# A mixture-of-experts layer's small slots: plain float32 first layer, second weight buffer, and another order of loads

## The chip, the cores and the metric

The kernel runs on one core of a Trainium2 chip. The metric is the device time of one execution in microseconds (us); three executions of the kernel before stand behind its median.

The engines go by the names of the profile: PE is TensorE (PEld its weight loads), DVE VectorE, ACT ScalarE, POOL GpSimd, SP SyncE, which here only issues DMAs.

## The reference, cut to what matters

```python
xn = _layernorm(x)                                    # x: 1 x 4096 x 256, float32
x = x + _L0_attn_ref(xn, ...) + _L0_ffn_ref(xn, ...)  # chunked attention, 16 small experts
xn = _layernorm(x)
x = x + _L1_attn_ref(xn, ...) + _L1_ffn_ref(xn, ...)  # mixture of scans, routed experts

def _L1_ffn_ref(x, gate_w, gate_b, expert_bias, w1, b1, w2, b2):
    gate_logits = jnp.einsum('bsd,ed->bse', x, gate_w) + gate_b + expert_bias
    top_idx = jnp.argmax(gate_logits, axis=-1)
    out = jnp.zeros_like(x)
    for e in range(8):
        mask = (top_idx == e)[..., None].astype(x.dtype)
        h = jax.nn.relu(jnp.einsum('bsd,df->bsf', x, w1[e]) + b1[e])   # 256 -> 1024
        y = jnp.einsum('bsf,fd->bsd', h, w2[e]) + b2[e]                # 1024 -> 256
        out = out + mask * y
    return out
```

The change is in `_L1_ffn_ref` alone.

## The kernel before

The program has five stages in time: the first layer over 8 groups of 512 tokens (to about 530 us), scan steps of groups 0 to 3 with the routing of tokens to experts beside them (to 666 us), the routed experts (666 to 920 us), the scans of groups 4 to 7 (to 1055 us) and a tail.

**Routed experts.** Each token goes to one expert. Its row is scattered into blocks of 128 rows that all belong to one expert, and the blocks are worked off in 23 slots: 16 big ones of 256 rows (two blocks, W = 256) and 7 small ones of 128 rows (W = 128). `ROUND = 3`: a round is big, big, small (k = 0, 1, 2), round r has slots 3r to 3r + 2, the last round only its two big ones. Which expert a slot has is known on the chip alone: SP reads the number from the table `slot_e` into a register (`expert`, line 1200) and takes weights, `b1` and `b2` from there. Round 0 and the last are written out, rounds 1 to 6 are a loop.

**A slot on PE** (`slot`, line 1342): layer 1, with the weights standing in the array and the slot's rows moving (8 x 2 products of 128x128 with W columns, in four quarters q), then the transposes of the next slot's rows (`rows_T`), then layer 2 (lines 1365 to 1373, 24 matmuls for a block). Every product is made of three matmuls of a split value: each float32 operand is split into a high part in the format fp32r and a low part, and high x high, high x low and low x high are added up (`mm3`, lines 376 to 378). In other places the kernel makes a plain float32 product with one `pe.matmul` call: at line 1076 it is 8 of them in each of the 8 groups, 128x128 with 128 columns. The trace has two records for each.

**What the other engines do for a slot n.** ACT: high part of the second half of `w2` (`w2_half`, line 1418), for each quarter of layer 1 the relu into `t32` (line 1436) and its high part `eT_h` (line 1444), between them the high parts of the two halves of the next slot's `w1` (`w1_half`, line 1411), the next slot's rows `sT_h` (line 1423), and the first half of the next `w2`. DVE makes each low part behind it (lines 1703, 1708, 1714, 1720) and adds `b2` to the output of the slot before (`rows_out`, line 1729). In round 0 DVE also makes pieces of the mixture's weights (`mixture_pieces`).

**Loads.** SP issues a slot's DMAs one behind the other (`slot`, line 1240), and waits in that order too: the store of the output before, `b2`, the second half of the next `w2`, the rows of the slot after next, the next `b1`, both halves of the `w1` of the slot after next, the first half of its `w2`. `raw1` and `raw2` are single buffers for the raw weights; a half of 512 KB is loaded again when DVE has made its low part. So each slot loads 2 MB of weights.

## Time and profile before

| | us |
|---|---|
| median of 3 executions | 1064.11 (1063.23 to 1064.56) |
| profiled execution | 1067.93 |
| its span, first to last instruction | 1066.2 |
| PE busy in the span | 1040.6 (98%) |
| ACT, DVE busy | 639.0, 772.7 |
| granted TensorE clock, mean | 0.993 |

The span is one execution seen by the profiler; around it lie 1.7 us. PE's busy time counts a matmul from its start to its modelled end, and matmuls overlap: what one costs is read from the distance of starts.

### The profile page before, as it was taken

How to read it: one execution, taken by the hardware profiler on the slowest of the kernel's cores; microseconds unless marked ns; L12 is line 12 of the kernel's file. 1: busy time of each engine (PE TensorE's matmuls, PEld its weight loads, DVE VectorE, ACT ScalarE, POOL GpSimd, SP SyncE). 2: the span in 40 equal slices, each digit the busy share in tenths (PEclk: the TensorE clock that was granted, in tenths of full speed). 3: DMA queues.
4: the chain of work that ended last, by engine and by line, in shares of the span. 5: the costliest groups of instructions: out<-in, count | busy, mean ns of one | idle time of the engine just before them, and what ended most of it. 6: DMA issues, size and time to landing. Idle time of an engine off the chain costs nothing. (4 is left out here: it accounts for less than half of the span.)

```text
span 1066.2 us, 20295 instructions
## 1 busy us (share of the span) xinstructions
PE 1040.6 (98%) x6692; PEld 934.5 (88%) x6692; DVE 772.7 (72%) x1284; ACT 639.0 (60%) x1152; POOL 368.1 (35%) x306
## 2 busy tenths in 40 slices
PE   6999999999999999999999999899999999999996
PEld 5898888989889898888877888899999999988885
DVE  4875756656574666757769789887778787588888
ACT  4554444444444454545555657789888989566664
POOL 2454453444435344452552882000000000164451
PEclk9999999999999999999999999899999999999998
DMA  5206111020111201413246366578777878332324
GB/s 160 90 32 221 41 40 59 4 88 6 39 59 39 98 0 60 160 60 139 81 161 256 113 228 231 163 231 271 239 259 238 269 243 259 125 119 99 107 70 138
DMA packets 75280, 141.10 MB, mean 132 GB/s; under 512 B 10336, under 2 KB 42976, under 8 KB 74208
## 3 DMA queue, kind: packets, MB, share of 16 engines
q1 hardware_dynamic: 65872, 126.94, 35.5%
q0 software_dynamic: 3072, 8.39, 2.3%
q10 hardware_dynamic: 6288, 5.16, 1.4%
q8 instruction: 26, 0.43, 0.2%
q14 instruction: 22, 0.18, 0.1%
HBM read 101.87 MB, written 38.60 MB: 132 GB/s over the span
## 5 line engine op out<-in xcount | busy, mean ns | idle before, releaser
L719 POOL TENSOR_TENSOR acc<-acc,ytmp 128x512 f32<-128x512 f32 x120 | 156.6, 1305 | 248.4 <-ACT ytmp L810 229.6
L1398 ACT ACTIVATE act_o<-ps,scan_bias 128x512 f32<-128x512 f32 x192 | 129.8, 688 | 102.5 <-PE ps L378 81.0
L810 ACT ACTIVATE ytmp<-ps,sel 128x256 f32<-128x256 f32 x256 | 107.6, 472 | 99.7 <-PE ps L1027 99.1
L876 DVE SCALAR_TENSOR_TENSOR hT_l<-ps,hT_h 128x512 fp32r<-128x512 f32 x128 | 87.7, 685 | 106.5 <-ACT hT_h L773 106.4
L1025 PE MATMUL ps<-vals_h,hT_h 128*128 128x256 f32 x512 | 145.2, 284 | 0.8 <-DVE hT_l L876 0.7
L1026 PE MATMUL ps<-vals_l,hT_h 128*128 128x256 f32 x512 | 143.6, 281 | 0.0
L1027 PE MATMUL ps<-vals_h,hT_l 128*128 128x256 f32 x512 | 143.5, 280 | 0.0
L773 ACT ACTIVATE hT_h<-ps 128x512 fp32r<-128x512 f32 x128 | 76.5, 598 | 96.7 <-PE ps L378 96.5
L1535 POOL DMA_INDIRECT y_b<-y_d,pos_i x20 | 25.3, 1266 | 298.3 <-DMA y_d<-y_sb 276.7
L912 DVE SCALAR_TENSOR_TENSOR acc<-ps,sel,acc 128x256 f32<-128x256 f32 x240 | 103.9, 474 | 3.0 <-PE ps L1027 2.9
L376 PE MATMUL ps<-xT_h,keys_h 128*128 128x512 f32 x256 | 104.8, 409 | 0.7 <-DVE xT_l L417 0.7
L1657 DVE TENSOR_TENSOR_SCAN h_b<-a_b,hstate,xs_b 128x512 f32<-128x512 f32 x64 | 91.3, 1426 | 18.4 <-ACT a_b L1403 12.5
L1025 PEld LDWEIGHTS ps<-vals_h,hT_h 128*128 128x128 f32 x512 | 96.3, 188 | 9.2 <-issue 2.5
L376 PE MATMUL ps<-sT_h,w_h 128*128 128x256 f32 (+1 forms) x368 | 102.4, 278 | 1.2 <-DVE w_l L1703 1.2
L378 PE MATMUL ps<-sT_h,w_l 128*128 128x256 f32 (+1 forms) x368 | 102.6, 279 | 0.0
L377 PE MATMUL ps<-sT_l,w_h 128*128 128x256 f32 (+1 forms) x368 | 102.6, 279 | 0.0
L378 PE MATMUL ps<-xT_h,keys_l 128*128 128x512 f32 x256 | 101.1, 395 | 0.0
L377 PE MATMUL ps<-xT_l,keys_h 128*128 128x512 f32 x256 | 101.0, 395 | 0.0
L1026 PEld LDWEIGHTS ps<-vals_l,hT_h 128*128 128x128 f32 x512 | 96.2, 188 | 4.4
L1027 PEld LDWEIGHTS ps<-vals_h,hT_l 128*128 128x128 f32 x512 | 96.9, 189 | 0.0
L1371 PE MATMUL ps<-w_h,eT_h 128*128 128x256 f32 x312 | 90.3, 289 | 2.9 <-DVE eT_l L1720 2.9
L1372 PE MATMUL ps<-w_l,eT_h 128*128 128x256 f32 x312 | 88.3, 283 | 0.0
(223 smaller groups left out, 2824.2 us busy)
## 6 DMA issues: line engine op xcount, KB each, us to landing
raw<-w SPq DMA_DIRECT2D x92, 512.0 KB, 4.4
x1T<-xT_d SPq DMA_DIRECT2D x16, 512.0 KB
comb_b<-comb_d SPq DMA_DIRECT2D x8, 1024.0 KB
xs_d<-zeros ACTq DMA_DIRECT2D x1, 4992.0 KB, 18.6
x_in<-x SPq DMA_DIRECT2D x8, 512.0 KB, 4.1
x_d<-x SPq DMA_DIRECT2D x8, 512.0 KB, 4.6
xn_d<-xn SPq DMA_DIRECT2D x8, 512.0 KB, 2.7
xT_d<-nT_h SPq DMA_DIRECT2D x8, 512.0 KB, 2.6
```

Of the source, the lines that this page charges most:

```text
L376: pe.matmul(dst, wh, xh, start=start, stop=False)
L377: pe.matmul(dst, wh, xl, start=False, stop=False)
L378: return pe.matmul(dst, wl, xh, start=False, stop=stop)
L719: pool.tensor_tensor(dst[:, 2:4, :], acc[:, 2:4, :], ytmp[:, k % 2, :, :], ALU.add).then_inc(acc23, 1)
L810: act.activation(ytmp[:, k % 2, j - 2, :], yb(k, j), ACT.Copy, scale=sel[:, j, k:k + 1]).then_inc(y_23, 1)
L912: dve.scalar_tensor_tensor(out=dst[:, j, :], in0=yb(k, j), scalar=sel[:, j, k:k + 1], in1=acc[:, j, :], op0=ALU.mult, op1=ALU.add).then_in ...
L1025: pe.matmul(yb(k, j), hT_h[:, k % 2, s], vals_h[:, k, :], start=True, stop=False)
L1026: pe.matmul(yb(k, j), hT_h[:, k % 2, s], vals_l[:, k, :], start=False, stop=False)
L1027: last_mm = pe.matmul(yb(k, j), hT_l[:, k % 2, s], vals_h[:, k, :], start=False, stop=True)
L1371: pe.matmul(dst, eT_h[:, j, t], w2_h[:, j, :], start=j == 0, stop=False)
L1398: act.activation(act_o[:, i % 2, w, :], ps[:, 3 * (i % 2) + w, :], func, bias=scan_bias[:, w, i:i + 1]).then_inc(act_g, 1)
L1657: dve.tensor_tensor_scan(h_b[:, i % 2, :], a_b[:, i % 2, :], xs_b[:, i % 2, :], hstate[:, i:i + 1], ALU.mult, ALU.add).then_inc(scan_ok, 1)
```

## The change

In a small slot, layer 1 takes the raw float32 `w1` and unsplit rows: one plain `pe.matmul` in place of the three of `mm3`. For that a small slot has a weight buffer of its own, `w1_small` (8 KB a partition, loaded once a round by SP in slot k = 0), and its rows stand in `sT_small`, written by ACT alone. ACT and DVE split `w1` only for big slots (`bigs` counts them), so the calls of `w1_half` fall away in small slots and a big slot splits the `w1` of the next big one. The relu, its split and layer 2 of a small slot stay as they are. SP issues the second half of `w2` ahead of `b2`, the `w1` halves only in big slots, and reads five expert numbers a round in place of nine. `x1T` is moved up in SBUF.

```diff
+    def bigs(r, k):
+        return ST * (r + k // ROUND) + min(k % ROUND, ST)
+    def small(k):
+        return k % ROUND == ST
...
+            def load_w1_small(r, e):
+                if not zero(r):
+                    wait_alone(sp, l1_full, FJ // 2 * ROUND * r)
+                for h in (0, 1):
+                    sp.dma_start(w1_small[:, :, h * HALF1:(h + 1) * HALF1],
+                                 a["w1"][bass.ds(e, 1), h].rearrange("a p c f -> p (a c) f")).then_inc(w1s_in, 16)
...
+            def expert_at(r, o):
+                if o not in ahead:
+                    ahead[o] = expert(ROUND * r + o)
+                return ahead[o]
             def slot(r, k):
                 n = ROUND * r + k
+                if k == 0:
+                    ahead.clear()
                 if not zero(n):
                     store_y(*((r, k - 1) if k else (r - 1, ROUND - 1)))
-                load_b2(n)
                 if left(r, k) > 0:
-                    e = expert(n + 1)
-                    raw2_half(n + 1, 1, e)
-                    if left(r, k) > 1:
-                        load_rows(r, k + 2)
-                    load_b1(n + 1, e)
+                    raw2_half(n + 1, 1, expert_at(r, k + 1))
+                load_b2(expert_at(r, k))
                 if left(r, k) > 1:
-                    e = expert(n + 2)
-                    raw1_half(n + 2, 0, e)
-                    raw1_half(n + 2, 1, e)
-                    raw2_half(n + 2, 0, e)
+                    load_rows(r, k + 2)
+                    if k == 0:
+                        load_w1_small(r, expert_at(r, ST))
+                if left(r, k) > 0:
+                    load_b1(n + 1, expert_at(r, k + 1))
+                if not small(k) and bigs_left(r, k) > 1:
+                    e = expert_at(r, k + ROUND)
+                    raw1_half(bigs(r, k) + ST, 0, e)
+                    raw1_half(bigs(r, k) + ST, 1, e)
+                if left(r, k) > 1:
+                    raw2_half(n + 2, 0, expert_at(r, k + 2))
...
                     if q in (0, 2):
-                        pe.wait_ge(w1_lo, 2 * n + 1 + q // 2)
+                        if small(k):
+                            pe.wait_ge(w1s_in, 32 * (r + 1))
+                        else:
+                            pe.wait_ge(w1_lo, 2 * bigs(r, k) + 1 + q // 2)
...
                         for c in range(DC):
+                            if small(k):
+                                last_mm = pe.matmul(ps[:, q, (j % 2) * W:(j % 2 + 1) * W], w1_small[:, c, f],
+                                                    sT_small[:, c, :], start=c == 0, stop=c == DC - 1)
+                                continue
...
             def rows_hi(r, k):
                 n, (_, st) = ROUND * r + k, blocks(r, k)
                 act.wait_ge(T_full, n + 1)
-                act.activation(sT_h[:, :, 0:st * P], ps[:, 6, 0:DC * st * P].rearrange("p (c t) -> p c t", c=DC),
-                               ACT.Copy).then_inc(sT_hi, 1)
+                turned = ps[:, 6, 0:DC * st * P].rearrange("p (c t) -> p c t", c=DC)
+                if small(k):
+                    act.activation(sT_small[:], turned, ACT.Copy).then_inc(sT_ok, 1)
+                else:
+                    act.activation(sT_h[:], turned, ACT.Copy).then_inc(sT_hi, 1)
...
-                    if q == 1 and left(r, k) > 0:
-                        w1_half(n + 1, 0)
+                    if q == 1 and not small(k) and bigs_left(r, k) > 0:
+                        w1_half(bigs(r, k) + 1, n, 0)
```

**PE, the first small slot.** Before (`w_h`, `w_l` are the split `w1` in the rows with `sT`, the split `w2` in those with `eT`); the three rows of layer 1 come 16 times:

```order
L1373 MATMUL ps<-w_h,eT_l 128x256
L376 MATMUL ps<-sT_h,w_h 128x128
L377 MATMUL ps<-sT_l,w_h 128x128
L378 MATMUL ps<-sT_h,w_l 128x128
...
L1337 MATMUL ps<-ident,rows 128x128 x4
L1371 MATMUL ps<-w_h,eT_h 128x256
```

Now:

```order
L1415 MATMUL ps<-w_h,eT_l 128x256
L1395 MATMUL ps<-sT_small,w_small 128x128 x16
L1372 MATMUL ps<-ident,rows 128x128 x4
L1413 MATMUL ps<-w_h,eT_h 128x256
L1414 MATMUL ps<-w_l,eT_h 128x256
```

The 48 split matmuls of layer 1 have become 16 plain ones; what stands ahead of them and behind them is the same.

**SP, slot k = 0 of the first round.** Before, from the second half of the next `w2` (`raw_141`; `raw_140` is `raw1`, and the words in brackets are what a row waits for):

```order
L1213 DMA raw_141<-w 128x1024
L1221 DMA rows<-xs_d 128x256 [waits T_full]
L1226 ISA [waits t_ok]
L1226 DMA b1c<-b 128x8
L1200 TENSOR_LOAD slot_e
L1200 ISA x2
L1206 ISA [waits w1_lo]
L1206 DMA raw_140<-w 128x2x512
```

Now (`raw_142` is `raw2` here, `raw_141` is `raw1`):

```order
L1235 DMA raw_142<-w 128x1024
...
L1258 DMA b2b<-b 128x256
L1243 DMA rows<-xs_d 128x256 [waits T_full]
L1215 TENSOR_LOAD slot_e
L1215 ISA x2
L1228 ISA
L1228 DMA w_small<-w 128x2x512
...
L1248 ISA [waits t_ok]
L1248 DMA b1c<-b 128x8
...
L1221 ISA [waits w1_lo]
L1221 DMA raw_141<-w 128x2x512
```

Two loads of 512 KB for the small slot have come in ahead of the load of `b1` and of the two halves of `raw1`, and the load of `b2` has gone behind that of `w2`.

**ACT, the first small slot.** Before, from the end of the big slot ahead of it on (`t` is `t32`, `raw_140` `raw1`, `raw_141` `raw2`):

```order
L1423 ACTIVATE sT_h<-ps 128x2x128
L1411 ACTIVATE w_h<-raw_140 128x2x512
L1418 ACTIVATE w_h<-raw_141 128x1024 x2
L1436 ACTIVATE t_137<-ps,b1c 128x128 x2
L1444 ACTIVATE eT_h<-t_137 128x2x128
...
L1411 ACTIVATE w_h<-raw_140 128x2x512
...
L1423 ACTIVATE sT_h<-ps 128x512
L1411 ACTIVATE w_h<-raw_140 128x2x512
L1418 ACTIVATE w_h<-raw_141 128x1024
```

Now (`raw_141` is `raw1` here, `raw_142` `raw2`):

```order
L1467 ACTIVATE sT_small<-ps 128x256
L1453 ACTIVATE w_h<-raw_141 128x2x512
L1460 ACTIVATE w_h<-raw_142 128x1024 x2
L1481 ACTIVATE t_137<-ps,b1c 128x128 x2
L1489 ACTIVATE eT_h<-t_137 128x2x128
...
L1469 ACTIVATE sT_h<-ps 128x512
L1460 ACTIVATE w_h<-raw_142 128x1024
```

Between the first relu of the small slot and the next slot's rows both conversions of `w1` are gone, and with them the two on DVE; the small slot's own rows are written once, with no low part behind them.

## Rows read from the trace of the kernel before

**Rows 1.** The page: busy us of each engine, share of the span, instructions.
```profile
PE 1040.6 (98%) x6692; PEld 934.5 (88%) x6692; DVE 772.7 (72%) x1284; ACT 639.0 (60%) x1152; POOL 368.1 (35%) x306
```

**Rows 2.** Windows: length, busy PE, PEld, DVE, ACT, POOL; PEclk, DMA share, GB/s.
```profile
769.48:781.20 11.72, 11.72 (x102) 11.72 (x101) 9.91 (x12) 10.46 (x18) 0.00 (x0) 1.00 0.73 238
781.20:792.71 11.51, 11.51 (x101) 11.51 (x100) 8.61 (x11) 9.77 (x17) 0.00 (x0) 1.00 0.74 238
792.71:801.28 8.57, 8.57 (x78) 8.57 (x77) 6.13 (x10) 7.76 (x17) 0.00 (x0) 1.00 0.89 283
697.28:888.12 190.84, 190.84 (x1646) 190.84 (x1645) 149.78 (x194) 168.17 (x308) 0.00 (x0) 1.00 0.80 252
...
920.00:1055.40 135.40, 135.39 (x608) 111.12 (x607) 110.64 (x138) 83.98 (x126) 66.71 (x50) 1.00 0.35 117
```

**Rows 3.** PE's waits between 666 and 920 us: total, times, longest.
```profile
PE ps L1371 <- DVE eT_l L1720: 2.9, 1, 2.9
PE ps L376 <- DVE w_l L1703: 1.2, 1, 1.2
```

**Rows 4.** A window of slot 0, columns as in Rows 2.
```profile
677.40:683.30 5.90, 5.90 (x28) 5.90 (x29) 4.58 (x6) 3.05 (x6) 0.00 (x0) 0.50 0.77 258
```

**Rows 5.** PE's timeline, a small slot: start, us, line, what.
```profile
792.71 0.22 PE L376 MATMUL ps<-sT_h,w_h 128*128 128x128 f32 x1
...
798.02 0.62 PE L1337 MATMUL ps<-ident,rows 128*128 128x128 f32 x4
798.39 0.36 PE L1371 MATMUL ps<-w_h,eT_h 128*128 128x256 f32 x1
...
801.28 0.28 PE L376 MATMUL ps<-sT_h,w_h 128*128 128x256 f32 x1
```

**Rows 6.** PE's groups by shape: records | busy us, mean ns | idle.
```profile
L376 PE MATMUL ps<-sT_h,w_h 128*128 128x128 f32 x112 | 30.3, 271 | 0.0
...
L1076 PE MATMUL ps<-qT,xT 128*128 128x128 f32 x128 | 15.6, 275 | 0.0
```

**Rows 7.** PE's timeline, plain float32 products of one group.
```profile
164.66 1.95 PE L1076 MATMUL ps<-qT,xT 128*128 128x128 f32 x16
166.37 0.48 PE L376 MATMUL ps<-xT_h,keys_h 128*128 128x512 f32 x1
```

**Rows 8.** ACT's timeline in slots from 781.20 and 792.71.
```profile
782.82 0.84 ACT L1436 ACTIVATE t<-ps,b1c 128x256 f32<-128x256 f32 x2 [0.36 <-PE ps L378]
...
792.90 1.06 ACT L1418 ACTIVATE w_h<-raw 128x1024 fp32r<-128x1024 f32 x1 [1.25 <-PE ps L1373]
...
798.43 0.61 ACT L1436 ACTIVATE t<-ps,b1c 128x128 f32<-128x128 f32 x2
...
799.39 0.58 ACT L1423 ACTIVATE sT_h<-ps 128x512 fp32r<-128x512 f32 x1
```

**Rows 9.** DVE's timeline in the same two slots.
```profile
789.51 0.69 DVE L1720 TENSOR_TENSOR eT_l<-t,eT_h 128x512 fp32r<-128x512 f32 x1 [0.70 <-ACT eT_h L1444]
...
800.01 0.69 DVE L1708 TENSOR_TENSOR sT_l<-ps,sT_h 128x512 fp32r<-128x512 f32 x1
```

**Rows 10.** All engines' timeline, the small slot of round 0.
```profile
697.28 0.22 PE L376 MATMUL ps<-sT_h,w_h 128*128 128x128 f32 x1
...
700.26 1.22 DVE L1714 TENSOR_TENSOR w_l<-raw,w_h 128x1024 fp32r<-128x1024 f32 x1
...
701.40 0.76 DVE L1720 TENSOR_TENSOR eT_l<-t,eT_h 128x256 fp32r<-128x256 f32 x2
```

**Rows 11.** SP's issues in the slots from 769.48, 781.20 and 792.71.
```profile
777.41 0.33 SPq L1226 DMA_DIRECT2D b1c<-b  x1
...
790.39 2.35 SPq L1206 DMA_DIRECT2D raw<-w  x2
...
796.64 0.33 SPq L1213 DMA_DIRECT2D raw<-w  x1
```

**Rows 12.** The raw weights' loads, 512 KB each.
```profile
DMA to landing us min/median/max: 3.5/4.4/9.3
```

More of the change, by code:

```diff
@@ L156, in build @@
     end_a = ra.at
-    x1T = nc.alloc_sbuf_tensor_at("x1T", [P, 2, 2, DC, GT], F32R, offset=end_a - 8 * KB)
+    at_x1T = nc.sbuf_usable_end // 32 * 32 - 16 * KB
+    x1T = nc.alloc_sbuf_tensor_at("x1T", [P, 2, 2, DC, GT], F32R, offset=at_x1T)
     rb = Region(start_a)
@@ L185, in build @@
     eT_l = rc("eT_l", [P, FJ, SLOT], F32R)
+    sT_small = rc("sT_small", [P, DC, P], F32)
     rc.at = max(rc.at, rb.at)
@@ L201, in build @@
     mix2 = mix_buffers(rc, "2", TILES - 2 * JT, TILES)
+    w1_small = rc("w1_small", [P, DC, F1], F32)
     first_y = Region(at_raw)("first_y", [P, B_FIRST - 1, JT, D], F32)
@@ L230, in build @@
     sef = rr("sef", [P, N_ROUND * ROUND], F32)
-    assert rr.at - at_raw <= 16 * KB and end_a + 8 * KB <= nc.sbuf_usable_end
-    assert rc.at <= end_a - 8 * KB and max(rb.at, at_raw + 16 * KB) <= at_post
+    assert rr.at - at_raw <= 16 * KB and end_a <= at_x1T + 8 * KB
+    assert rc.at <= at_x1T and max(rb.at, at_raw + 16 * KB) <= at_post
     ps = nc.alloc_psum_tensor("ps", [P, 8, 512], F32)
@@ L574, in build @@
     scat = [sem(f"scat{b}") for b in range(XN_RING)]
-    b1_in, b2_in, rows_in = (sem(n) for n in ("b1_in", "b2_in", "rows_in"))
+    b1_in, b2_in, rows_in, w1s_in = (sem(n) for n in ("b1_in", "b2_in", "rows_in", "w1s_in"))
     r1_in, r2_in = [sem(f"r1_in{h}") for h in (0, 1)], [sem(f"r2_in{h}") for h in (0, 1)]
@@ L597, in blocks, with bigs_left @@
         return (4 * r + ST * k, ST) if k < ST else (T // P + r, 1)
+    def bigs(r, k):
+        return ST * (r + k // ROUND) + min(k % ROUND, ST)
+    def small(k):
+        return k % ROUND == ST
+    def bigs_left(r, k):
+        return N_BIG - 1 - bigs(r, k) if isinstance(r, int) else N_BIG
     def every_slot(slot, eng):
@@ L1200, in expert, with raw1_half @@
                 return sp.value_load(slot_e[0:1, bass.ds(n, 1)], min_val=0, max_val=E1 - 1)
-            def raw1_half(n, h, e):
-                if not zero(n):
-                    wait_alone(sp, w1_lo, 2 * (n - 1) + h + 1)
+            def raw1_half(nb, h, e):
+                if not zero(nb):
+                    wait_alone(sp, w1_lo, 2 * (nb - 1) + h + 1)
                 f = slice(h * HALF1, (h + 1) * HALF1)
@@ L1404, in step, with w1_half @@
                                bias=0.001).then_inc(a_ok, 1)
-            def w1_half(s, h):
-                act.wait_ge(r1_in[h], 16 * (s + 1))
-                if not zero(s):
-                    act.wait_ge(l1_full, FJ // 2 * (s - 1) + 2 * (h + 1))
+            def w1_half(nb, n, h):
+                act.wait_ge(r1_in[h], 16 * (nb + 1))
+                if not zero(nb):
+                    act.wait_ge(l1_full, FJ // 2 * n + 2 * (h + 1))
                 f = slice(h * HALF1, (h + 1) * HALF1)
@@ L1451, in slot @@
                     round_e(n, q, st * P)
-                    if q == 1 and left(r, k) > 0:
-                        w1_half(n + 1, 0)
+                    if q == 1 and not small(k) and bigs_left(r, k) > 0:
+                        w1_half(bigs(r, k) + 1, n, 0)
                 if left(r, k) > 0:
                     rows_hi(r, k + 1)
-                    w1_half(n + 1, 1)
+                    if not small(k) and bigs_left(r, k) > 0:
+                        w1_half(bigs(r, k) + 1, n, 1)
                     w2_half(n + 1, 0)
@@ L1475, in _ @@
                     if g == B_FIRST - 1 and i in (4, 6):
[L1476 removed]
+                        w1_half(0, 0, (i - 4) // 2)
                     if g == B_FIRST - 1 and i == MC - 3:
@@ L1698, in total, with w1_half @@
                     dve.tensor_tensor(x1_b[:], side4, x1_b[:], ALU.add).then_inc(fin_ok, 1)
-            def w1_half(s, h):
-                dve.wait_ge(w1_hi, 2 * s + h + 1)
+            def w1_half(nb, h):
+                dve.wait_ge(w1_hi, 2 * nb + h + 1)
                 f = slice(h * HALF1, (h + 1) * HALF1)
@@ L1705, in rows_lo @@
             def rows_lo(r, k):
[L1706 to L1709 removed]
+                dve.wait_ge(sT_hi, bigs(r, k) + 1)
+                dve.tensor_tensor(sT_l[:], ps[:, 6, :].rearrange("p (c t) -> p c t", c=DC), sT_h[:].bitcast(F32),
+                                  ALU.subtract).then_inc(sT_ok, 1)
             def w2_half(s, h):
@@ L1748, in slot @@
                     low_e(n, q, st * P)
-                    if q == 1 and left(r, k) > 0:
-                        w1_half(n + 1, 0)
+                    if q == 1 and not small(k) and bigs_left(r, k) > 0:
+                        w1_half(bigs(r, k) + 1, 0)
                 if left(r, k) > 0:
-                    rows_lo(r, k + 1)
-                    w1_half(n + 1, 1)
+                    if not small(k + 1):
+                        rows_lo(r, k + 1)
+                    if not small(k) and bigs_left(r, k) > 0:
+                        w1_half(bigs(r, k) + 1, 1)
                     w2_half(n + 1, 0)
```

10 lines of the change are left out of this document (3 added, 7 removed).

## The prediction

> **What bounds the kernel now.** The page first: PE is busy 98% of the span [rows 1]. That alone says little, so I read the windows. In the routed stage they show PE without a gap over 190.84 us at the full clock, while ACT is busy 168 and DVE 150 of them [rows 2]; the reader is to see that no other engine is full. PE's waits between 666 and 920 us are two, 1.2 and 2.9 us [rows 3], both in slot 0, where the granted clock then stands at 0.50, the level of 1.2 GHz, for 5.9 us [rows 4]; all other slots run back to back. After the slots PE is full again until 1055.40 [rows 2]. So in the slots the length of PE's instruction stream sets the time, and what PE saves there moves the rest of the program forward by as much, as long as the engines and loads behind it keep up.
>
> **What PE saves.** A small slot takes 8.57 us [rows 2]: layer 1 from 792.71 to 798.02 is 5.31 us for 48 matmuls, or 0.111 each; the transposes take 0.37 and layer 2 from 798.39 to 801.28 takes 2.89 [rows 5]. The new layer 1 is 16 plain products of 128x128 with 128 columns. The trace has this very shape in line 1076: 128 records for 8 groups of 8 products, mean 275 ns [rows 6], so two records a product. One group's 16 records last 1.95 us from the first start to the last end [rows 7]; without the 0.275 of the last one, 15 steps are 1.675 us, 0.112 a step. Thus 32 records take 31 steps or 3.46 us, and with one step of 0.11 to the transposes 3.57 us. That saves 5.31 - 3.57 = 1.74 us in a small slot, which becomes 6.83 us long, and 7 x 1.74 = 12.2 us in all. The bounds: the eight products of rows 7 hand over to the next line after 1.71 us, twice that is 3.42 us and 13.2 us saved; at the step of layer 2 (2.89 / 24 = 0.120 [rows 5]) 32 records take 3.85 us, and 10.2 us are saved. I take 12.2, since the row is of the same shape and type.
>
> A rule of the Trainium skill speaks against the change. Its page "FP8 and Floating Point Precision", section "TensorE Precision Notes", says that a true FP32 product makes four passes through the array; and the Trainium skill's page "TensorE: Matmul & The Clock Gate", section "Back-to-back issue gap", gives N / 2.4 + 2.5 ns for one, 56 ns at 128 columns. By these, 16 x 4 passes are an estimated 3.6 us and 48 single ones 2.7, and the seven slots would be 6.3 us slower. The trace agrees on the plain products (0.214 us each, four times 0.053 [rows 7]) and not on the split ones: a step there is 0.111 [rows 5], twice the page's figure. The measured steps decide.
>
> **What ACT and DVE lose.** In small slots ACT no longer converts two halves of `w1` and DVE makes no low parts of them. PE waits for neither now [rows 3], so this gains nothing by itself, but it is the cover of the saving. In the small slot ACT then has: half of `w2` (0.19 us after the slot's start, 1.06 long [rows 8]), four quarters of relu and split at 0.96 (798.43 to 799.39 [rows 8]), the next rows and another half of `w2`, about 6.2 us of 6.83. With two more halves of about 1 us it would have had 8.1 and set the slot's length itself. In order of time: the first quarter of layer 1 lies in PSUM about 1.17 us after the start (8 steps and one duration of 0.275); ACT's four quarters end at about 5.0, DVE's low part at about 5.5. PE wants the last one at 3.57 + 0.37 + 0.75 x 2.89 = 6.1: hidden by 0.6. The next slot's rows follow on ACT and DVE (0.69 for the low part [rows 9]), done at about 6.3 of 6.83. Both are close, but neither is late.
>
> One place isn't covered. In the small slot of round 0, DVE is late from its mixture pieces: slot 2 starts at 697.28, and its first low part of `eT` is ready only at about 701.83 (start 701.40, two of them in 0.76 us [rows 10]). Layer 2 could now begin at 697.28 + 3.57 + 0.37 = 701.22. PE waits 0.6 us there, once; the 1.22 us conversion of `w2` ahead of it on DVE [rows 10] is what holds it.
>
> **The loads.** The bytes are the same, 2 MB of weights a slot in the mean. A round falls from 31.80 to 30.06 us, so the 252 GB/s at a DMA share of 0.80 [rows 2] become 267 at 0.85. But they are spread otherwise: slot k = 0 now issues 3 MB of weights and about 0.5 MB of rows, `b2` and outputs, 3.67 million bytes in 11.72 us, 313 GB/s. The densest slot so far has 283 at a share of 0.89 [rows 2]; in proportion that is 0.98, so the queue is full there and spills into k = 1, which has 2 MB as before.
>
> What is queued behind the two new loads is `b1` of the next slot. Now SP issues it 7.9 us into slot k = 0 (777.41 - 769.48 [rows 2, 11]). The new pair ahead of it costs SP at most the 2.35 us that two issues of `w1` take with their wait [rows 11], so `b1` is issued at about 10 us and the second half of `w1_small` at about 9.3. A load of 512 KB lands 3.5 to 9.3 us after its issue, in the median 4.4 [rows 12], which is 12.8 to 13.7 us by the first and the median, and `b1` right behind it. ACT needs `b1` at its first relu, 1.62 us into the next slot (782.82 [rows 8]), that is at 13.3. A delay costs PE nothing at first: DVE's last low part of that slot ends at 790.20 [rows 9], and PE wants it at the last quarter of layer 2, 792.71 less a quarter of 48 x 0.120, or 791.27 [rows 2, 5]. So `b1` may land until 14.4. I take no cost. The `raw1` halves behind `b1` have several us more.
>
> The second half of the next `w2` is the load that could trouble the shortened slot. SP issues it 3.93 us into the small slot now [rows 2, 11]; in the new order, without two number reads and `b2` ahead of it, as soon as the buffer is free, about 2.5 us in (ACT's half ends at 793.96 [rows 8], DVE's takes 1.22 [rows 10]). It lands at 6.9 by the median; ACT looks for it at 6.83 + 0.19 = 7.0, and not before 7.4 would the next relu be late. The four number reads saved a round lie on SP, which no engine waits for once this load is early; I count them at nothing.
>
> **The sum.** -12.2 + 0.6 = -11.6 us. The rows come from the execution of 1067.93 us, span 1066.2; the median of the three runs is 3.8 lower. The difference is taken from the median: 1064.1 - 11.6 = **1052.5 us**.
>
> **The rivals.**
> 1. *The loads take a part back.* The bunched slot k = 0 brings `b1` or `raw1` late by more than the slack. For: the proportional share of 0.98, 0.6 to 1.1 us of slack. Against: every load now lands without PE waiting. With `b1` at 14.9 us PE loses 0.5 us in each of 7 rounds, 3.5 us: 1056.0, and anything from 1054.5 to 1060 by the same way.
> 2. *Slower, by the same `b1`.* It decides when PE waits over 11.6 / 7 = 1.66 us a round, that is from a landing at 16.1 us on. If the second half of `w1_small` takes the longest landing seen, 9.3 us [rows 12], `b1` comes at 18.6 and PE waits 4.2 us in each of 7 rounds: 1052.5 + 29 = 1082. Against: that landing is the maximum, the median is half of it.
> 3. *The plain products cost four passes at the step of a split matmul.* 64 x 0.111 = 7.1 us in place of 5.31, seven times +1.8: 1076.7. Rows 7 speak against it: 8 products in 1.71 us, not 3.55. The count of passes is that of the Trainium skill, "FP8 and Floating Point Precision", "TensorE Precision Notes".
> 4. *No change*: the shortened slot is held to its old 8.57 us by ACT, or by the `w2` half. The chain above leaves ACT 0.6 us, and would have to be wrong by 1.7.
>
> **How the numbers follow.** Forecast 0.79 (1050.5 to 1054.5), rival 1 0.13, rival 2 0.04, rival 3 0.02, rival 4 0.02. A difference of 0.2%, 2.1 us, is about what a measurement of this kernel can tell from none. Faster are the forecast and rival 1: 0.92; same 0.02; slower 0.06. The range takes the upper end of the saving (13.2 with no wait in slot 2: 1050.9), the spread of the runs (1.3), and above the lower end (10.2 less 0.6: 1054.5) and the nearer part of rival 1: 1049.9 to 1056.5.
>
> **What would show it.** Right: line 1395 with 32 records a small slot, 0.112 apart; small slots 6.8 us long, big ones unchanged; slot 0 as before, with its half clock; one wait of about 0.6 us on `eT_l` in slot 2, and no other of PE until the tail. Wrong: PE idle in each round at the relu's results in slot k = 1 with ACT waiting for `b1` or `raw`; ACT without gaps in small slots and PE waiting there for `eT_l` or `sT`; steps of 0.2 us in line 1395; or the half clock coming back in other slots.

## The result: faster by 0.5%, well short of the forecast

Before: 1064.45 us (1063.23 to 1065.21). After: 1059.7 us (1058.99 to 1061.23). The ratio is 0.9949, 95% interval [0.9939, 0.9959]. The medians differ by 4.7 us; the ratio stands for 5.4, and its interval allows 4.4 to 6.5. Forecast was 11.6, to 1052.5 us (1049.9 to 1056.5): the sign was right, less than half of the gain came, and the time lies outside the range.

The page of the kernel after, answering to [rows 1]: PE is as full as before, with 112 records less (16 in each of seven small slots).

```profile
PE 1032.7 (98%) x6580; PEld 920.4 (87%) x6580; DVE 753.9 (71%) x1263; ACT 626.3 (59%) x1138; POOL 366.8 (35%) x306
```

Windows of the kernel after, columns as in [rows 2]: a small slot, the first big slot of the next round (k = 0), its second (k = 1), then slots 1 to 22, then the four scan groups behind them to the last record of TensorE ahead of the tail.

```profile
787.54:794.34 6.80, 6.80 (x62) 6.80 (x61) 4.85 (x8) 5.42 (x15) 0.00 (x0) 1.00 0.98 332
794.34:806.42 12.08, 11.99 (x102) 11.80 (x101) 8.37 (x10) 10.86 (x18) 0.00 (x0) 1.00 0.71 224
806.42:817.92 11.50, 11.50 (x100) 11.50 (x99) 8.52 (x11) 9.78 (x18) 0.00 (x0) 1.00 0.86 264
...
683.80:908.94 225.14, 223.32 (x1905) 222.06 (x1904) 161.15 (x214) 189.36 (x359) 0.00 (x0) 1.00 0.76 247
908.94:1046.61 137.67, 137.67 (x609) 110.91 (x608) 110.49 (x138) 84.79 (x126) 65.77 (x50) 1.00 0.34 116
```

The small slot is 6.80 us in place of 8.57, as forecast (6.83). But slot k = 0 has grown from 11.72 to 12.08, and the DMA engines are fullest (0.98) in the small slot, not in k = 0 (0.71), where the prediction looked for it.

Slots 1 to 22 of the kernel before (its scan groups behind them are in [rows 2], from 920.00 on):

```profile
685.79:919.82 234.03, 234.03 (x2017) 234.02 (x2016) 179.69 (x233) 203.03 (x373) 0.00 (x0) 1.00 0.75 237
```

Slots 1 to 22 gained 234.03 - 225.14 = 8.9 us. From the end of the slots to the end of the span there were 146.35 us (919.82 to 1066.17), and there are 148.44 (908.94 to 1057.38): 2.1 us lost where the diff changes no instruction. The rest of the profiles' difference is slot 0, 19.0 us long in the profile of before and 16.5 in that of after. Its layer 2 is 1.2 us shorter, with less of it at the lower of the two clock levels (0.50, 1.2 GHz [rows 4]): the granted clock was 0.65 in the mean before and 0.76 after (where it was 1.00, in experiment 10, layer 2 took 5.71 us). Before, then after:

```profile
677.35:685.79 8.44, 8.44 (x49) 8.44 (x49) 6.27 (x11) 3.81 (x6) 0.00 (x0) 0.65 0.76 254
676.55:683.80 7.25, 7.25 (x48) 7.25 (x49) 6.03 (x9) 3.81 (x6) 0.00 (x0) 0.76 0.90 287
```

That layer takes 5.7 to 8.6 us over the traces of this study, and nothing is read from it. Its layer 1 is 1.3 us shorter because PE's 1.2 us wait for `w_l` [rows 3] is gone; experiment 1 shows why.

**Where the slots lost.** TensorE's timeline in the small slot of round 0 (answers to [rows 10]): layer 1 takes 3.57 us, the transposes are done at 699.2, and layer 2 starts only at 700.75.

```profile
695.31 3.73 PE L1395 MATMUL ps<-sT_small,w_small 128*128 128x128 f32 x32
698.88 0.60 PE L1372 MATMUL ps<-ident,rows 128*128 128x128 f32 x4
700.75 0.35 PE L1413 MATMUL ps<-w_h,eT_h 128*128 128x256 f32 x1 [1.27 <-issue]
```

The wait in all is 1.5 us; 0.6 was forecast. And layer 2 of slot k = 0 takes 5.81, 6.18, 5.69, 6.04, 6.07, 6.01 and 6.03 us in rounds 1 to 7, in place of 5.69 each: 2.0 us. With 12.2 gained: -12.2 + 1.5 + 2.0 = -8.7, against the 8.9 of the windows.

**Where the scan groups lost.** TensorE's timeline: the first matmul of two neighbouring groups, after and before (at the same places of the program).

```profile
943.41 0.39 PE L379 MATMUL ps<-x1T,WB_h 128*128 x1
...
977.89 0.39 PE L379 MATMUL ps<-x1T,WB_h 128*128 x1
```
```profile
953.68 0.39 PE L376 MATMUL ps<-x1T,WB_h 128*128 x1
...
987.52 0.39 PE L376 MATMUL ps<-x1T,WB_h 128*128 x1
```

A group takes 34.48 us after and 33.84 before, without a gap in either. Start to start, its 144 matmuls step 233.3 ns in place of 229.0, all eight groups alike. Of the diff one thing touches them: `x1T`, which they stream, stands elsewhere in SBUF. Experiment 1 tests it alone.

### The profile page after: what moved, and what is told of

The parts are those of the page before. It is cut to its first block and busy times, and to the rows that moved or that the text cites. A ratio compares the mean times of both kernels' runs of the same rounds, so it can differ in the third digit from the quotient of the medians.

```text
span 1057.4 us, 19967 instructions
## 1 busy us (share of the span) xinstructions
PE 1032.7 (98%) x6580; PEld 920.4 (87%) x6580; DVE 753.9 (71%) x1263; ACT 626.3 (59%) x1138; POOL 366.8 (35%) x306
## 5 line engine op out<-in xcount | busy, mean ns | idle before, releaser
L1415 PE MATMUL ps<-w_h,eT_l 128*128 128x256 f32 x312 | 87.7, 281 | 0.0
L1765 DVE TENSOR_TENSOR eT_l<-t,eT_h 128x512 fp32r<-128x512 f32 (+1 forms) x92 | 55.8, 610 | 39.7 <-ACT eT_h L1489 39.4
L379 PE MATMUL ps<-x1T,WB_h 128*128 128x512 f32 (+1 forms) x192 | 76.5, 399 | 0.3 <-DMA x1T<-xT_d 0.3
```

The source lines that it names most:

```text
L379: pe.matmul(dst, wh, xh, start=start, stop=False)
```

## The experiments

Sixteen kernels ran; ratios are to the kernel before, on the same chip. Where medians of two measurements are compared, some 0.7 us is noise: the median of the kernel before itself lay between 1064.45 and 1065.16. An address is the byte offset in a partition; "96 by 256" means that it leaves 96 when divided by 256. The kernel before has `x1T` at 211,296, the change at 212,960.

**1. `x1T`'s place alone**, on the kernel before:
```diff
-    x1T = nc.alloc_sbuf_tensor_at("x1T", ..., offset=end_a - 8 * KB)
+    x1T = nc.alloc_sbuf_tensor_at("x1T", ..., offset=nc.sbuf_usable_end // 32 * 32 - 16 * KB)
```


> The kernel before with one edit: x1T stands at the place that the change gives it (byte 212,960 of each partition in place of 211,296); nothing else of the change. Theory P (place): the 1,152 scan matmuls that stream x1T step 0.233 us each in place of 0.229, so 8 groups of 144 cost about 5 us more: 1069.4 us, slower by 0.5%, with a mean step of 0.233 in all eight groups. Rival R (the longer step comes from something else, such as the loads, the code around or the day of the profile): no change, 1064.4 within 1 us, step 0.229.

Measured: 1067.35 us, 1.0020 [1.0012, 1.0029], slower by 2.3 us by the medians. The timeline, same rows:
```profile
952.70 0.39 PE L376 MATMUL ps<-x1T,WB_h 128*128 x1
...
987.18 0.39 PE L376 MATMUL ps<-x1T,WB_h 128*128 x1
```
34.48 us, the step of the kernel after. Theory P holds, rival R falls. The price is half of the 5 us expected: from the end of the slots to the end of the span it is 148.55 us (146.35 before), and what the groups ahead of the slots lose is not seen behind them: slot 1 starts at 681.6 to 684.6 us in the nine traces with the longer step, and at 681.3 to 685.8 in the nine others. The traces show where it goes. Slot 0 does start later with the longer step, at 666.5 to 668.2 us against 665.0 to 666.8 (1.5 us in the mean). But in its layer 1 PE waits for DVE's `w_l` in the nine others, 1.1 to 1.5 us, and in these nine it does not: what slot 0 starts later, this wait gives back for the most part.

**2. `x1T` back by 128 bytes**, in the changed kernel:
```diff
-    at_x1T = nc.sbuf_usable_end // 32 * 32 - 16 * KB
+    at_x1T = nc.sbuf_usable_end // 32 * 32 - 16 * KB - 128
```


> The changed kernel with x1T 128 bytes lower in each partition (byte 212,832; the old place 211,296 is now taken by w1_small). It lies 1,536 bytes above the old place, so it has the old place's remainder by 512. Theory P with the low address bits as cause: the step of a scan matmul goes back to 0.229 us, 5 us are won, about 1054.7 us. Theory P with the region as cause (the last 16 KB of the partition, whatever the low bits): the step stays at 0.233 and the time at 1059.7. Rival R: no change either, 1059.7, but then the run that moves x1T alone shows no change as well.

Measured: 1057.13 us, 0.9930 [0.9917, 0.9943]; 2.6 us less than the change by the medians. The rows:
```profile
942.08 0.39 PE L379 MATMUL ps<-x1T,WB_h 128*128 x1
...
975.93 0.39 PE L379 MATMUL ps<-x1T,WB_h 128*128 x1
```
33.85 us: 128 bytes bring the old step back, so it is the low bits of the address and not the region. The size expected (5 us) was again twice what came.

**3. The mixture pieces**, all at the end of slot 0:
```diff
-                if k < 2:
-                    mixture_rank(dve, link, mix2, 2 * k)
-                    mixture_rank(dve, link, mix2, 2 * k + 1)
-                if k == 1:
+                if k == 0:
+                    for j in range(M):
+                        mixture_rank(dve, link, mix2, j)
                     mixture_top(dve, link, mix2)
```


> The changed kernel with all of the second mixture's rank and top pieces on VectorE at the end of slot 0, none in slot 1. Theory D (VectorE's mixture pieces stand ahead of the low part of eT in slot 2 and hold its layer 2): the idle time ahead of slot 2's layer 2 goes from 1.5 us to under 0.1 us and the kernel gains 1.2 to 1.6 us, 1058.3 us, since slot 1 has some 3 us of idle VectorE time to take the pieces up. Rival (ACT's b1 wait in slot 1 or the w2 conversion holds slot 2, not the pieces): the wait stays over 1 us and the time at 1059.7; or slot 1 becomes late by the pieces and the gain is lost there.

Measured: 1058.44 us, 0.9944 [0.9931, 0.9956]. Slot 2's layer 2 starts 0.36 us after the first of its transposes, as in the other small slots: theory D holds for the wait. The gain, 1.2 us by the medians, is not clear of the noise, since the interval overlaps that of the change; in this trace slots 1 to 22 take 225.58 us against 225.14, as layer 2 of k = 0 is longer in some rounds.

**4. The next round's second `w1` later**: its two loads move from slot k = 1 into the small slot, behind `b1`.
```diff
-                if not small(k) and bigs_left(r, k) > 1:
-                    e = expert_at(r, k + ROUND)
+                kb = {0: 0, 1: None, 2: 1}[k]
+                if kb is not None and bigs_left(r, kb) > 1:
+                    e = expert_at(r, kb + ROUND)
...
```


> The changed kernel with the two w1 loads for the next round's second big slot issued in the small slot, behind its loads of b2, rows and b1, in place of the slot ahead of it, where they stand in SyncE's queue ahead of the w2 halves and b1 of the next round's first big slot. Theory Q (transfers of 512 KB that are not needed for 7 us delay the w2 half and b1 that ACT waits for, so the first big slot's layer 2 is late): layer 2 of those slots goes from 6.0 to 5.7 us in rounds 1 to 7, a gain of about 2.0 us, 1057.7 us; ACT's waits for raw and b1c fall from 20 us in sum to under 8. Rival (ACT is late by its own work or by the shorter small slot, not by the loads): layer 2 stays at 6.0 us and the time at 1059.7.

Measured: 1059.65 us, 0.9948 [0.9935, 0.9961]: nothing. Theory Q falls as it was stated: ACT still waits 11.2 us for raw and 10.5 for b1c, and layer 2 is long now in k = 0, now in k = 1.

**5. Half of a `w2` load left out** in the small slots, but for one partition:
```diff
-                sp.dma_start(raw2[:, j, :],
-                             a["w2"][bass.ds(e, 1), h].rearrange("a p j d -> p (a j) d")).then_inc(r2_in[h], 16)
+                sp.dma_start(raw2[0:parts, j, :],
+                             a["w2"][bass.ds(e, 1), h].rearrange("a p j d -> p (a j) d")[0:parts]).then_inc(r2_in[h], 16)
...
-                    raw2_half(n + 1, 1, expert_at(r, k + 1))
+                    raw2_half(n + 1, 1, expert_at(r, k + 1), 1 if small(k) else P)
```

> The changed kernel in which the second half of w2 for the first big slot of rounds 1 to 7, loaded during the small slot ahead of it, is cut from 128 partitions (512 KB) to one (4 KB); the rest of that half keeps the values of the slot before, so those slots' results leave out that load. Theory W (raw2 is a single buffer: that half can be asked for only some 2.7 us into the small slot, when the half before it is rounded, and lands 5 to 6 us later, past the end of a small slot that now lasts 6.8 us): ACT's wait for raw falls from 12.7 us to under 4 us, layer 2 of those slots goes to 5.7 us, a gain of some 2 us, 1057.7 us. Rival B (b1c, a single buffer too, holds ACT on its own): ACT's wait for b1c takes over, layer 2 stays over 5.9 us and the time at 1059.7 within 0.7.

Measured: 1059.5 us, 0.9950 [0.9933, 0.9966]: no gain, yet the trace tells the most. Layer 2 of k = 0 is 5.69 us in every round from 1 to 7, as theory W says. But now k = 1 is late, 6.20, 5.99, 6.22, 6.54 and 6.47 us in rounds 2 to 6. SP's issues and ACT's timeline of round 5 (slot k = 0 starts at 824.22):
```profile
833.01 1.35 SPq L1228 DMA_DIRECT2D w_small<-w  x2
834.69 0.34 SPq L1248 DMA_DIRECT2D b1c<-b  x1
```
```profile
839.27 0.84 ACT L1481 ACTIVATE t<-ps,b1c 128x256 f32<-128x256 f32 x2 [2.07 <-DMA b1c<-b]
```
`b1` is issued 10.5 us into k = 0, behind the pair of `w1_small`, and ACT has it at 15.05. That is rival 1 of the prediction, at its place and for its reason (it had PE lose from a landing at 14.4 us on). In the kernel after, ACT waits for `b1` in k = 1 too, 0.8 to 1.1 us in rounds 1 to 6, but there its relu starts 2.1 to 2.3 us into the slot and PE loses nothing.

**6. Three `b1` buffers**, one for each slot of a round, loaded ahead of the rows:
```diff
-    b1c = rc("b1c", [P, FJ], F32)
+    b1c = rc("b1c", [P, ROUND, FJ], F32)
...
-                    wait_alone(sp, t_ok, FJ * n)
+                    wait_alone(sp, t_ok, FJ * (n - 1) + 2)
...
                 load_b2(expert_at(r, k))
+                if left(r, k) > 0:
+                    load_b1(n + 1, k + 1, expert_at(r, k + 1))
                 if left(r, k) > 1:
                     load_rows(r, k + 2)
...
```


> The changed kernel with three b1 buffers, one for each slot of a round, and the load of b1 issued ahead of the rows, as soon as the first relu of the slot ahead is done. Theory B (b1 lands too late since its single buffer is free only when the small slot's last relu is done): ACT's wait for b1c goes from 6.5 us to under 1 us, layer 2 of the first big slots goes from 6.0 to 5.7 us, a gain of about 2 us, 1057.7 us. Theory W (the w2 half holds ACT first): the b1c wait goes, the wait for raw stays near 12 us, and the gain is under 1 us, 1059 us.

Measured: 1058.51 us, 0.9935 [0.9917, 0.9953]. ACT waits for b1c no more (for raw 4.9 us, 12.7 in the kernel after), and from slot 3 on no layer 2 has a gap. Slot 2 waits 0.55 us, near the 0.6 of the prediction. But every one is longer, here two of big slots (5.69 before and after):
```profile
770.09:775.93 5.84, 5.84 (x52) 5.84 (x50) 4.84 (x6) 4.72 (x8) 0.00 (x0) 1.00 0.70 244
781.71:787.55 5.84, 5.84 (x52) 5.84 (x50) 4.45 (x5) 4.58 (x9) 0.00 (x0) 1.00 0.79 277
```
The two added buffers push `w2_h` and `w2_l`, which layer 2 streams, up by 64 bytes. So the stall was cured and its gain was spent on a place again; experiments 10 and 11 part the two.

**7. Experiments 4 and 6 together.**

> Both the three b1 buffers, loaded ahead of the rows, and the next round's second w1 loaded behind them in the small slot in place of the slot ahead. If each single load is only moved from one wait to the other (the transfers of the small slot fill the 16 DMA engines, so that something is late whatever the order), ACT's wait for DMA stays over 12 us and the time within 1 us of the run with three b1 buffers alone. If the order counts (what is needed soon goes first), ACT's wait for DMA falls under 6 us, layer 2 of the first big slots is 5.7 us, and the time is 1057.5 us.

Measured: 1059.09 us, 0.9944 [0.9928, 0.9959], no better than 6: with `b1` ahead, the place of the `w1` loads in the queue counts for nothing.

**8. `x1T` at a multiple of 256**, in the changed kernel:
```diff
-    at_x1T = nc.sbuf_usable_end // 32 * 32 - 16 * KB
+    at_x1T = nc.sbuf_usable_end // 32 * 32 - 16 * KB - 224
```

> The changed kernel with x1T 224 bytes lower (byte 212,736, a multiple of 256), to see which bits of the address set the step of a scan matmul. If only the place 32 bytes under a multiple of 512 is slow: the step is 0.229 us, as at 212,832 and 211,296, and the time 1057.1 us. If a round address is better still: a step under 0.227 us and 1056 us or less. If a round address is worse: a step of 0.233 us or more and 1059.7 us or more.

Measured: 1059.17 us, 0.9944 [0.9928, 0.9960]; step 233.3 ns, groups 34.48 us. A round address is no better than the one that the change took.

**9. All three undone**: `x1T` at 212,832, the pieces in slot 0, three `b1` buffers behind `w1_small`.

> The changed kernel with x1T at the step of 0.229 us (byte 212,832), the mixture pieces of VectorE all in slot 0, and three b1 buffers that stand behind w1_small, so that w2_h and w2_l keep their place. If the three losses found so far are separate and add up (x1T's place 2.6 us by the run that moves it back, the pieces 1.2 us, the wait for b1 about 2 us): 1053.5 us. If they are one loss seen three times, or ACT or the DMA engines take it back: 1056 to 1057 us.

Measured: **1053.01 us**, 0.9891 [0.9876, 0.9906], 6.7 us less than the change, where the single runs (2, 3 and 10) give 2.6 + 1.2 + 3.1 = 6.9 by their medians. This beats both kernels. The window of its slots 1 to 22:
```profile
682.97:904.75 221.78, 221.78 (x1905) 221.68 (x1904) 162.48 (x216) 188.97 (x359) 0.00 (x0) 1.00 0.76 253
```
234.03 - 221.78 = 12.25 us: layer 1's saving of 12.2, whole, and no gap of TensorE.

**10. Three `b1` buffers that move nothing else.**
```diff
-    b1c = rc("b1c", [P, ROUND, FJ], F32)
+    rc.at += 32
...
     w1_small = rc("w1_small", [P, DC, F1], F32)
+    b1c = rc("b1c", [P, ROUND, FJ], F32)
```


> The changed kernel with three b1 buffers, loaded ahead of the rows, that stand behind w1_small, with the old 32 bytes left free: no other tensor moves. With the buffers in the old place everything behind them stood 64 bytes higher, and every matmul of layer 2 stepped some 3 ns more. Theory P2 (the place of w2_h and w2_l, which layer 2 streams, did that): layer 2 is 5.69 and 2.88 us everywhere from slot 3 on, slots 1 to 22 take some 222 us in place of 225.0, and the time is 1056.7 us. Rival (the loads of b1 that come earlier, or three buffers, make layer 2's steps longer): 5.84 and 2.95 us again, and 1058.5 us.

Measured: 1056.62 us, 0.9924 [0.9911, 0.9937], 3.1 us less than the change. A small slot and k = 0, for comparison with the windows of the kernel after:
```profile
785.69:792.49 6.80, 6.80 (x62) 6.80 (x61) 4.59 (x8) 5.91 (x15) 0.00 (x0) 1.00 0.86 284
792.49:804.22 11.73, 11.73 (x103) 11.73 (x101) 8.79 (x11) 10.26 (x18) 0.00 (x0) 1.00 0.62 205
```
Layer 2 is 5.69 us in both big slots of rounds 1 to 6, but for one of 5.76. Only slot 2 still waits, 1.6 us: here ACT waits 0.83 us for `raw1` in slot 1. Slots 1 to 22 took 223.3 us where 222 was expected. ACT's timeline into the same k = 0:
```profile
791.85 1.07 ACT L1461 ACTIVATE w_h<-raw 128x1024 fp32r<-128x1024 f32 x1 [0.56 <-DMA raw<-w]
793.85 1.06 ACT L1461 ACTIVATE w_h<-raw 128x1024 fp32r<-128x1024 f32 x1 [0.93 <-DMA raw<-w]
794.82 0.82 ACT L1482 ACTIVATE t<-ps,b1c 128x256 f32<-128x256 f32 x2
```
It still waits for both halves of `w2`, but starts the relu 2.33 us into the slot.

**11. 64 unused bytes behind `b1c` in the kernel before:**
```diff
     b1c = rc("b1c", [P, FJ], F32)
+    rc.at += 64
```

> The kernel before with 64 unused bytes behind b1c, so that b2b, w1_h, w1_l, w2_h and w2_l stand 64 bytes higher; nothing else. Theory P2: layer 2 of a big slot goes from 5.69 to 5.84 us and of a small one from 2.89 to 2.96 us, 16 x 0.15 + 7 x 0.07 = 2.9 us in all, about 1067.3 us; layer 1 keeps its time, since what it streams (sT_h, sT_l) does not move. Rival (no such effect of the place): 1064.5 us and 5.69 us.

Measured: 1068.07 us, 1.0025 [1.0016, 1.0033], slower by 2.9 us by the medians. In this order: layer 1 of a big slot with its transposes, its layer 2, and layer 2 of the small slot ahead of it:
```profile
768.65:774.63 5.98, 5.98 (x54) 5.98 (x53) 5.11 (x7) 5.69 (x11) 0.00 (x0) 1.00 0.81 255
774.63:780.47 5.84, 5.84 (x52) 5.84 (x51) 4.83 (x6) 4.66 (x8) 0.00 (x0) 1.00 0.70 227
765.69:768.65 2.96, 2.96 (x28) 2.96 (x27) 2.27 (x5) 2.93 (x7) 0.00 (x0) 1.00 0.78 242
```
5.84 and 2.96 as expected. Layer 1 was not to change, and is 0.04 us shorter; it has its stationary `w1_h` and `w1_l` 64 bytes higher. Sixty-four bytes that nobody reads cost more than half of what the change brought.

**12. SP's order alone**, on the kernel before (with `expert_at` as the change has it):
```diff
-                load_b2(n)
                 if left(r, k) > 0:
-                    e = expert(n + 1)
-                    raw2_half(n + 1, 1, e)
-                    if left(r, k) > 1:
-                        load_rows(r, k + 2)
-                    load_b1(n + 1, e)
+                    raw2_half(n + 1, 1, expert_at(r, k + 1))
+                load_b2(expert_at(r, k))
+                if left(r, k) > 1:
+                    load_rows(r, k + 2)
+                if left(r, k) > 0:
+                    load_b1(n + 1, expert_at(r, k + 1))
...
```

> The kernel before with the changed order of SyncE's queue alone: the w2 half ahead of b2, and five reads of expert numbers in a round in place of nine; the first layer stays as it was. The prediction priced this part at nothing, since ACT waits for loads only 0.6 us in slots 3 to 22 of the kernel before: 1064.4 us within 1 us. Rival: ACT or VectorE gain from earlier loads (the waits of the slots fall) and 2 us or more are won, 1062 us; or b2 lands late and y_sb holds the next slot: slower by 2 us.

Measured: 1065.54 us, 1.0001 [0.9993, 1.0010]. Nothing, as priced.

**13. The step by start address**, read behind the kernel's work:
```diff
             to_rows(GROUPS - 1)
+            pe.wait_ge(act_g, 3 * MC * GROUPS)
+            flat = x1T[:].rearrange("p r a c t -> p (r a c t)")
+            for W in (GT, D):
+                for at in [8 * n for n in range(32)] + [2, 4, 6]:
+                    for n in range(4):
+                        for k in range(DC):
+                            m = at + k * GT
+                            mm3(pe, ps[:, n, 0:W], WB_h[0][0][:, k, 0:P], WB_l[0][0][:, k, 0:P],
+                                flat[:, m:m + W], flat[:, m + 2 * GT:m + 2 * GT + W], k == 0, k == DC - 1)
```


> The kernel before with extra TensorE work behind its last result: for each of 32 start addresses of the streamed operand, 32 bytes apart over 1 KB from x1T's place (plus three that are 8, 16 and 24 bytes above it), 24 split matmuls of 512 columns and 24 of 256, with the scan's weights; the products go to free PSUM banks and are used by nothing. Some 280 us longer, which says nothing by itself; the step at each address is what is read. If the low bits of the start address set the step (theory P): 0.229 us where the address leaves 352 by 512, 0.233 where it leaves 480, 256 or 128, with 256 columns some 3 ns more at 128 than at 64, and one pattern that repeats over the 1 KB. If the step depends on the region or on the other tensors around: one step for all, about 0.229 us.

Four windows, each the 24 matmuls of 512 columns at one address, from 211,488 on, 32 bytes further each time (32, 64, 96 and 128 by 256):
```profile
1094.99:1100.44 5.45, 5.45 (x25) 4.50 (x24) 0.00 (x0) 0.00 (x0) 0.00 (x0) 1.00 0.00 0
1100.44:1106.04 5.60, 5.60 (x25) 4.50 (x24) 0.00 (x0) 0.00 (x0) 0.00 (x0) 1.00 0.00 0
1106.04:1111.54 5.50, 5.50 (x25) 4.51 (x24) 0.00 (x0) 0.00 (x0) 0.00 (x0) 1.00 0.01 3
1111.54:1117.15 5.61, 5.61 (x25) 4.51 (x24) 0.00 (x0) 0.00 (x0) 0.00 (x0) 1.00 0.00 0
```
The pattern repeats every 256 bytes, four times over the 1 KB, to about 1 ns, but for the very first address, which holds the start. Ns a matmul, from the first start at one address to the first at the next, by 24; median of the four repeats:
```
address by 256      0      32      64      96     128     160     192     224
512 columns     233.2   227.7   233.5   229.4   233.8   233.3   234.1   233.5
256 columns     118.1   119.7   118.0   118.0   119.4   118.8   117.4   113.6
```
The kernel before had `x1T` at 96 by 256, the change moved it to 224. DMA, ACT and DVE do next to nothing here, so it is no contention with them.

**14 to 16. Every streamed operand at the best address of this table.** 14: the version of experiment 9 with `x1T` at 32 by 256, `sT_h`, `sT_l`, `w2_h` and `w2_l` at 224 (the diff below, and the small mixture buffers ahead of `raw1`). 15: the version of experiment 9 with `at_x1T = 212768` and nothing else. 16: the kernel before with the three places, by padding alone.
```diff
+    at_x1T = 212512
...
+    rc.at += 192
     sT_h = rc("sT_h", [P, DC, SLOT], F32R)
...
-    rc.at += 32
     b2b = rc("b2b", [P, D], F32)
```

> The version with all three losses undone (1053.0 us) and every streamed operand at the start address with the shortest step in the run that read the step at each address: x1T at 32 by 256 (227.1 ns for 512 columns, 228.9 before), sT_h and sT_l at 224 by 256 (113.3 ns for 256 columns in place of 119.7 at 32), w2_h and w2_l at 224 by 256 (113.3 in place of 117.8 at 64). If these steps hold in the kernel and TensorE stays the bound: 1,152 x 1.8 ns, 768 x 6.4 ns and 936 x 4.5 ns less, 2.1 + 4.9 + 4.2 us, of which nearly all shows: 1042 to 1043 us. If ScalarE, at some 10.3 us of work in a slot that would fall from 11.5 to 11.0 us, or the loads take most of it back: 1046 to 1050 us. If the steps read by themselves do not carry over to the kernel's own operands: 1051 to 1053 us.

> The version with all three losses undone and x1T alone at 32 by 256 (byte 212,768). If the step read there carries over: 0.2271 us in place of 0.2289 in the scan matmuls, 34.48 and 33.85 us for a scan group's step become 33.6 us, and 1051.3 us in place of 1053.0. If not: 1053.0 us.

> The kernel before with the three streamed operands at the same start addresses by 256 (x1T 32, sT 224, w2 224) by unused bytes ahead of them, and nothing else. If the place is a matter of its own, apart from the change: 2.1 + 4.9 + 4.2 us less as in the version above, 1053 to 1054 us, by which places alone are worth more than the change was (4.7 us). If the kernel before is held by ScalarE or the loads as soon as the slots get shorter: 1056 to 1062 us. If the steps do not carry over: 1064.4 us.

Measured: 14: 1054.32 us, 0.9893 [0.9878, 0.9909]. 15: 1052.83 us, 0.9888 [0.9873, 0.9903]. 16: 1063.68 us, 0.9988 [0.9977, 0.9999]. Layer 2 of a k = 0 and of a k = 1 slot in run 14, and layer 1 of the first:
```profile
770.17:775.72 5.55, 5.55 (x51) 5.55 (x50) 4.55 (x6) 4.59 (x8) 0.00 (x0) 1.00 0.64 213
781.62:787.36 5.74, 5.74 (x52) 5.74 (x50) 4.36 (x5) 4.51 (x8) 0.00 (x0) 1.00 0.82 288
764.05:769.81 5.76, 5.76 (x50) 5.76 (x49) 4.07 (x6) 5.03 (x9) 0.00 (x0) 1.00 0.62 185
```
The row for 512 carries over: a group takes 33.53 us in all three. The row for 256 does not as a whole: layer 1 of a big slot takes 5.76 us where 5.4 was expected (5.68 before the move), layer 2 is 5.55 in one slot of a round and 5.74 in the other, and TensorE has no gap in either, so neither ACT nor the loads took it. The 10th and the 46th matmul of the same two layers:
```profile
771.30 0.28 PE L1415 MATMUL ps<-w_h,eT_h 128*128 128x256 f32 x1
...
775.38 0.28 PE L1415 MATMUL ps<-w_h,eT_h 128*128 128x256 f32 x1
...
782.76 0.28 PE L1415 MATMUL ps<-w_h,eT_h 128*128 128x256 f32 x1
...
787.00 0.28 PE L1415 MATMUL ps<-w_h,eT_h 128*128 128x256 f32 x1
```
That is 113.3 ns a matmul in one and 117.8 in the other. The first is the table's figure for 224; the second has the same buffers at the same addresses, so at 256 columns the address alone does not set the step. In layer 1 the place of `sT` was not tested by itself: in 14 and 16 `w1_h` and `w1_l`, which stand in the array there, moved by 160 bytes (by 256) too.

What 15 gains in the scan groups, 1.1 us from the slots' end on, is less than these runs can tell from experiment 9; ahead of the slots PE only waits longer for `w_l`, 1.5 us. 16 gains 1.0 us by the medians, and from the slots' end on it takes 1.1 us less; slots 1 to 22 gain nothing (234.30 us).

## Why the prediction was wrong, point by point

- **PE's saving, 12.2 us: right.** Line 1395 has 32 records a small slot, 112 ns apart, layer 1 is 3.57 us in all seven, and experiment 9 shows the whole 12.25. By the Trainium skill's "FP8 and Floating Point Precision", section "TensorE Precision Notes", a product would be four passes; the trace shows two records of 112 ns, 0.223 us, near the prediction's four times 0.053, and the split product it replaces costs three steps of 111 ns. The time agrees with four passes, though the trace counts records and not passes, and the change gained all the same.
- **What ACT and DVE do in a small slot: right.** In the slot from 787.54, ACT's four quarters end 5.1 us in and DVE's low part 5.6 (forecast 5.0 and 5.5).
- **The move of `x1T`: the first step that failed, since there was none.** The text on the change names the move in a sentence; the sum has no term for it and no rival names it. It costs 4.3 ns in each of 1,152 matmuls, of which 2.1 to 2.6 us show: those of groups 4 to 7, where PE sets the time. What groups 0 to 3 lose is covered by the wait for `w_l` in slot 0, which the prediction saw [rows 3]. The cause is shown by moving `x1T` alone (1), back (2), to a third place (8), and by the table (13).
- **Slot 2, 0.6 us: right in mechanism, mis-sized.** It was 1.5 us. The forecast took DVE's times of before; in the kernel after, ACT's first relu of slot 1 starts 2.5 us into the slot in place of 1.6, after a wait for `b1`, and hands DVE its work 0.9 us later. Where ACT waits for no load in slot 1 (6), slot 2 waits 0.55 us, near the forecast; without the mixture pieces (3) the wait is gone.
- **The loads, "I take no cost" for `b1` and nothing for the half of `w2`: the second step that failed, wrong by 2 to 3 us.** Rival 1 (0.13) had the mechanism, `b1` late by more than the slack, and experiment 5 shows it at its place, k = 1. In the kernel after PE loses one slot earlier, in k = 0, to `w2` and `b1` together. ACT's waits between 704 and 905 us (before: 0.6 us for raw, none for b1c):
```profile
ACT w_h L1460 <- DMA raw<-w: 12.7, 13, 1.5
ACT t L1481 <- DMA b1c<-b: 6.5, 10, 1.0
```
SP's issues in the small slot from 787.54, and ACT's timeline behind it:
```profile
788.52 0.34 SPq L1235 DMA_DIRECT2D raw<-w  x1
...
790.24 0.34 SPq L1235 DMA_DIRECT2D raw<-w  x1
...
792.67 0.33 SPq L1248 DMA_DIRECT2D b1c<-b  x1
```
```profile
794.20 1.06 ACT L1460 ACTIVATE w_h<-raw 128x1024 fp32r<-128x1024 f32 x1 [1.06 <-DMA raw<-w]
796.14 1.06 ACT L1460 ACTIVATE w_h<-raw 128x1024 fp32r<-128x1024 f32 x1 [0.89 <-DMA raw<-w]
797.42 0.84 ACT L1481 ACTIVATE t<-ps,b1c 128x256 f32<-128x256 f32 x2 [0.21 <-PE ps L381]
```
  The reader is to see that PE had the first quarter of layer 1 ready long before 797.42 (the slot began at 794.34, a quarter takes 1.4 us), so the last row's wait is not PE's but that of `b1`. It is the last of three: the two halves of `w2` held ACT 1.06 and 0.89 us first. The prediction had the second half land 6.9 us into the small slot, by the median load of 4.4; it was issued at 2.70, near the 2.5 of the forecast, and landed at 8.6 (796.14), 5.9 after its issue. `b1c` is one buffer: its load can be issued only when the small slot's last relu has run, 5.1 us into a slot that now lasts 6.8, behind two halves of `w2`, `y`, `b2` and the rows, with the DMA engines 0.98 busy. Before the change it was issued as long ahead of the slot's end (1.7 us), and the relu could start 3.4 us after the issue; now it starts 4.75 after it. So what grew is the time of the transfer, beside a DMA share of 0.98 in place of 0.89 [rows 2]. The relu starts 3.1 us into slot k = 0, 1.7 before. By the prediction's own slack (14.4 us, or 2.7 into the slot) that is 0.4 too late, and PE loses 0.35 there. The error lay in the place: the forecast added up what each slot *issues* and found k = 0 the densest (an estimated 0.98), while transfers issued at the end of k = 1 land in the small slot, and that had lost a fifth of its length. A `b1` of its own for each slot (10) takes the loss away, though ACT still waits for `w2` there; less traffic ahead of it (4) only moves the loss, and one half of `w2` less (5) clears k = 0 and moves it to k = 1.
- **SP's order, nothing: right** (12).
- **Rivals 2 to 4**: not seen. PE lost some 0.3 us a round, where 1.66 would have decided for slower.
- **Open.** -12.2 + 1.5 + 2.0 + 2.1 = -6.6 by the traces, -4.7 by the medians and -5.4 by the ratio (to -6.5 by the interval). No run settles the difference. What sets the step for 256 columns in the kernel is open as well.

## What to carry to other kernels

A tensor that moves in SBUF is an edit with a price of its own: before costing a diff, list the offsets of every streamed operand before and after, also of those that a new buffer pushes along, and read its step in the first trace. When a stage gets shorter, ask of each single-buffered load when it may be issued and what is in flight then: here nearly the same bytes had a fifth less time, and the loads took longer to land. When a cure moves a stall without a gain, as in experiments 4 and 5, look for a second load that the first one covered.
